# Last batch's routed rows placed into the experts' slots by 0/1 matrix products on TensorE; its scatters carry 16-byte tags

## The edit

The columns of a row are now the four tags first, then the 128 floats. The last batch's scatters carry only the 16 bytes of tags, to a view of the table with 4-float rows; the other batches' scatters are as before, but the last one of batch 2 is issued inside the tail. As soon as the first three batches' scatters are done, the 128-float parts of all slots are loaded in four DMAs ("early"), transposed on TensorE and kept as `hT_early`. For the last batch, VectorE builds for each expert a 0/1 matrix (128 tokens x 256 slots for each of four tiles, `spread`), and TensorE multiplies the batch's rows by it, four products per expert, which gives the transposed rows in their slots; VectorE adds `hT_early` (`fill`). The tags are loaded after the last scatter, in four DMAs. PSUM banks of gate, up and down are single now, ScalarE copies the down result, and VectorE weighs it in SBUF. Left out of the diff below: declarations, and a small table of slot numbers (`place_no`) made on GpSimd.

```diff
-    TOKEN, FIRST, W1, W2 = range(E, E + 4)
-    ROW = E + 4
+    TOKEN, FIRST, W1, W2 = range(4)
+    TAG = 4
+    ROW = TAG + E
     NOWHERE = 2 * N
     QT = HU * TB
     UNITS = B * G
     HALF = 16
-    PIECES = 8
-    EP = NE // PIECES
+    TARGETS = ((0, 2), (2, NE))
...
+    tag_rows = slot_rows.rearrange("s (n x) -> (s n) x", x=TAG)
...
+        hT_early = room(k_op[:, :, :, :], "ghs").bitcast(F32).rearrange("p (e s) -> p e s", s=CAP)
+        spots = (room(q_op[:, :, :, :], "ghs").bitcast(F32).rearrange("p (i t s) -> p i t s", t=TB, s=CAP),
+                 room(v_op[:, :, :, :, :], "gthc").rearrange("p (i t s) -> p i t s", t=TB, s=CAP))
...
+        GATE_BANK, UP_BANK, SLOT_BANK = 0, 1, 3
+
         def down_bank(d, k):
 
-            return 6 + d % 2 if d < SPLIT_DOWN or k == 0 else d % 2
+            return 6 if d < SPLIT_DOWN or k == 0 else 2
+
+        EARLY_BANKS = (0, 1, 6, 2)
+
+        def spot(e):
+
+            return spots[e // 2 % 2][:, e % 2, :, :]
+
+        def piece_of(e):
+            return next(i for i, (e0, e1) in enumerate(TARGETS) if e0 <= e < e1)
...
-            for i in range(2):
-                sp.wait_ge(s_scat[i], B // 2 * (16 * 2 * TB))
-            for i in range(PIECES):
-                chunks = slice(i * EP * CC, (i + 1) * EP * CC)
-                sp.dma_start(xs[:, chunks, :].rearrange("p (e c) r -> p e c r", c=CC),
-                             slot_rows.rearrange("(e p c) r -> p e c r", p=P, c=CC)[:, i * EP:(i + 1) * EP, :, :]
-                             ).then_inc(s_xs[i], 16)
+            slots_v = slot_rows.rearrange("(e p c) r -> p e c r", p=P, c=CC)
+            xs_v = xs.rearrange("p (e c) r -> p e c r", c=CC)
+            sp.wait_ge(s_scat[0], B // 2 * (16 * 2 * TB))
+            sp.wait_ge(s_scat[1], 16 * 2 * TB)
+            sp.wait_ge(pv_mm, UNITS * TB)
+            for e0 in (0, NE // 2):
+                for k in range(CC):
+                    sp.dma_start(xs_v[:, e0:e0 + NE // 2, k, TAG:ROW], slots_v[:, e0:e0 + NE // 2, k, TAG:ROW]).then_inc(s_early, 16)
+            sp.wait_ge(s_scat[1], B // 2 * (16 * 2 * TB))
+            for i, (e0, e1) in enumerate(TARGETS):
+                for k in range(CC):
+                    sp.dma_start(xs_v[:, e0:e1, k, 0:TAG], slots_v[:, e0:e1, k, 0:TAG]).then_inc(s_xs[i], 16)
...
+            def scatter(job, first=0, last=2 * TB):
+
                 b, n, t0, t1, _ = job
+                cols, to = (slice(0, TAG), tag_rows) if b == B - 1 else (slice(0, ROW), slot_rows)
                 pool.wait_ge(h2_ok, n + 1)
                 pool.wait_ge(token_ok, max(1, b))
                 pool.wait_ge(w2_ok, n + 1)
@@ -617,10 +646,12 @@
                 for k in range(2):
                     for t in range(t0, t1):
                         j = k * TB + t
+                        if not first <= j < last:
+                            continue
                         nc.gpsimd.indirect_dma_start(
-                            out=slot_rows, out_offset=bass.IndirectOffsetOnAxis(ap=dest[:, b % 2, j:j + 1], axis=0),
-                            in_=routed[:, b % 2, t, :], in_offset=None,
-                            bounds_check=SLOTS - 1, oob_is_err=False).then_inc(s_scat[b % 2], 16)
...
+                if b == B:
+                    roots(LAST_JOBS[0])
+                    scatter(JOBS[B - 2], 2 * TB - 1)
+                    tokens(B - 1)
+                    roots(LAST_JOBS[1])
+                    for step in (rows, scatter):
+                        for job in jobs:
+                            step(job)
+                    continue
                 tokens(b - 1)
                 for step in (roots, rows, scatter):
                     if step is scatter and b + 1 < B:
@@ -641,12 +681,14 @@
                     if step is scatter and b < B:
                         destinations(b - 1)
                         carry_on(b - 1)
-                    for job in jobs:
-                        step(job)
+                    if step is scatter:
+                        scatter(jobs[0], 0, 2 * TB - (b == B - 1))
+                    else:
+                        step(jobs[0])
...
-            for job in LAST_JOBS:
-                post_gap(job)
+
+            def early_slots(i):
+
+                act.wait_ge(early_t, i + 1)
+                nc.scalar.activation(hT_early[:, 2 * i:2 * i + 2, :], ps[:, EARLY_BANKS[i], :].rearrange("p (e s) -> p e s", s=CAP),
+                                     ACT.Copy).then_inc(early_ok, 1)
+
+            post_gap(LAST_JOBS[0])
+            early_slots(0)
+            early_slots(1)
+            post_gap(LAST_JOBS[1])
             nc.scalar.activation(silu_warm[:, :], root[:, 0:1], ACT.Silu)
+            early_slots(2)
+            early_slots(3)
 
             for e in range(NE):
-                act.wait_ge(slot_t, e + 1)
-                if e >= 2:
-                    act.wait_ge(up_mm, e - 1)
-                nc.scalar.activation(xT[:, e % 2, :], ps[:, e % 2, 0:CAP], ACT.Copy).then_inc(slot_ok, 1)
                 act.wait_ge(gate_mm, e + 1)
                 if e >= 2:
                     act.wait_ge(hid_ok, e - 1)
-                nc.scalar.activation(gate[:, e % 2, :], ps[:, 4 + e % 2, :], ACT.Silu).then_inc(gate_ok, 1)
+                nc.scalar.activation(gate[:, e % 2, :], ps[:, GATE_BANK, :], ACT.Silu).then_inc(gate_ok, 1)
+                for k0, k1 in ((0, CC),) if e < SPLIT_DOWN else ((k, k + 1) for k in range(CC)):
+                    act.wait_ge(dn_mm, down_count(e, k0))
+                    nc.scalar.activation(y_sb[:, e * CC + k0:e * CC + k1, :], ps[:, down_bank(e, k0), k0 * E:k1 * E
+                                                                                ].rearrange("p (k e) -> p k e", e=E), ACT.Copy
+                                         ).then_inc(y_ok, 1)
...
+            def codes(job):
+
+                _, n, t0, t1, _ = job
+                dve.wait_ge(place_mm, n + 1)
+                nc.vector.tensor_tensor(code[:, t0:t1, :], columns(job, NE).rearrange("p (t n) -> p t n", n=NE),
+                                        mask[:, t0:t1, :], ALU.mult).then_inc(code_ok, 1)
+
+            def spread(e, t0=0, t1=TB):
+
+                if e >= 4:
+                    dve.wait_ge(slot_t, e - 3)
+                wide = [P, t1 - t0, CAP]
+                nc.vector.tensor_tensor(spot(e)[:, t0:t1, :], place_no[:, None, :].broadcast_to(wide),
+                                        code[:, t0:t1, e:e + 1].broadcast_to(wide), ALU.is_equal).then_inc(spot_ok, 1)
...
-                nc.vector.tensor_copy(dest[:, b % 2, :].rearrange("p (k t) -> p k t", k=2)[:, :, t0:t1], dest_f[:, :, t0:t1]
-                                      ).then_inc(dest_ok, 1)
+                nc.vector.tensor_scalar(dest[:, b % 2, :].rearrange("p (k t) -> p k t", k=2)[:, :, t0:t1], dest_f[:, :, t0:t1],
+                                        float(ROW // TAG), None, ALU.mult).then_inc(dest_ok, 1)
...
+                codes(job)
+                if i == 1:
+                    dve.wait_ge(code_ok, 2)
+                    spread(0, job[2], job[3])
...
+                if i == 0:
+                    dve.wait_ge(code_ok, 1)
+                    spread(0, job[2], job[3])
...
-            for e in range(NE + 1):
-                if e < NE:
-                    if e % EP == 0:
-                        slot_targets(e // EP)
-                    dve.wait_ge(gate_ok, e + 1)
-                    dve.wait_ge(up_mm, e + 1)
-                    if e >= 2:
-                        dve.wait_ge(dn_mm, e - 1)
-                    nc.vector.tensor_tensor(hid[:, e % 2, :, :], ps[:, 2 + e % 2, :].rearrange("p (f s) -> p f s", s=CAP),
-                                            gate[:, e % 2, :].rearrange("p (f s) -> p f s", s=CAP), ALU.mult
-                                            ).then_inc(hid_ok, 1)
-                if e >= 1:
-                    d = e - 1
-                    dve.wait_ge(slotw_ok, d // EP + 1)
-                    for k0, k1 in ((0, CC),) if d < SPLIT_DOWN else ((k, k + 1) for k in range(CC)):
-                        dve.wait_ge(dn_mm, down_count(d, k0))
-                        cs = slice(d * CC + k0, d * CC + k1)
-                        nc.vector.tensor_tensor(y_sb[:, cs, :], ps[:, down_bank(d, k0), k0 * E:k1 * E
-                                                                   ].rearrange("p (k e) -> p k e", e=E),
-                                                slot_w[:, cs, None].broadcast_to([P, k1 - k0, E]), ALU.mult).then_inc(dn_ok, 1)
+            def fill(e):
+
+                dve.wait_ge(slot_t, e + 1)
+                dve.wait_ge(early_ok, e // 2 + 1)
+                if e >= 2:
+                    dve.wait_ge(up_mm, e - 1)
+                nc.vector.tensor_tensor(xT[:, e % 2, :], ps[:, SLOT_BANK, 0:CAP], hT_early[:, e, :], ALU.add).then_inc(slot_ok, 1)
+
+            def hidden(e):
+
+                dve.wait_ge(gate_ok, e + 1)
+                dve.wait_ge(up_mm, e + 1)
```

(159 more changed lines are left out.)

## The program it belongs to

```python
x = x + ga * attn(layernorm(x) * (1 + ca) + sa)
h = layernorm(x) * (1 + cb) + sb
logits = h @ router_w.T + router_b
top_vals, top_ids = top_k(logits, 2); top_probs = softmax(top_vals)
for e in range(8):
    tok, slot = nonzero(top_ids == e, size=CAPACITY)   # a token's choice of e
    xin = h[tok]; w = top_probs[tok, slot]
    a = xin @ W[e]; b = xin @ V[e]
    y = (a * (b * sigmoid(b))) @ W_out[e]
    out[tok] += y * w
x = x + gb * out
```

## The kernel as it stood

| | |
|---|---|
| time, median of 3 runs | 294.94 us (294.77 to 295.1) |
| profiled execution | 296.39 us, span 294.6 us |
| busy: PE / DVE / ACT / POOL | 254.3 / 222.9 / 182.4 / 135.9 us |
| chain that ended last, by engine | PE 43%, DVE 22%, issue 12%, POOL 8%, ACT 7%, DMA 6% |

### Profiler output for the unedited kernel

How to read it: one execution, slowest core, us unless ns; L and a number is a source line. 1 busy time by engine, 2 the same in 40 slices (tenths; PEclk the granted TensorE clock), 3 DMA queues, 4 the chain that set the end, 5 groups by cost and what they waited for, 6 DMA issues and landing times.

```text
span 294.6 us, 6141 instructions
## 1 busy us (share of the span) xinstructions
PE 254.3 (86%) x2155; PEld 119.9 (41%) x2155; DVE 222.9 (76%) x489; ACT 182.4 (62%) x345; POOL 135.9 (46%) x200
## 2 busy tenths in 40 slices
PE   7987889999999999999999999999978796999100
PEld 7443333322323333333323323323328696899100
DVE  4885899999999998999898999898315710465146
ACT  2557539899898797888798878688871300323000
POOL 7148699991049050364024077013178571166600
PEclk9999999999999999999999999999999997999855
DMA  7466753134541234363225437000000004011183
GB/s 205 111 176 170 197 151 95 62 132 139 183 125 55 81 130 124 134 173 142 62 59 148 129 102 220 5 3 1 4 8 21 0 17 122 27 45 44 50 304 123
DMA packets 26429, 30.05 MB, mean 102 GB/s; under 512 B 5077, under 2 KB 19859, under 8 KB 26272
## 3 DMA queue, kind: packets, MB, share of 16 engines
q1 hardware_dynamic: 22496, 25.60, 29.2%
q0 software_dynamic: 1536, 2.05, 2.3%
q10 hardware_dynamic: 2368, 2.02, 2.1%
HBM read 16.16 MB, written 14.52 MB: 104 GB/s over the span
## 4 chain that ended last, share of the span: by engine, by line
PE 43%; DVE 22%; issue 12%; POOL 8%; ACT 7%; DMA 6%; POOLq 1%; SPq 1%; ACTq 0%; DVEq 0%
PE ps L1438 14%; DVE neg_max L964 12%; PE ps L1424 10%; PE ps L1409 6%; POOL choice_rows L652 4%; POOL slot_rows L620 3%; ACT probs L806 3%; PE ps L1365 2%; DMA k_op<-k_stack 1%; PE ps L1478 1%; PE ps L1607 1%; DMA qk<-choice_rows 1%; PE ps L1451 1%; DMA x_sb<-in_L_attn_x 1%; PE ps L1465 1%
## 5 line engine op out<-in xcount | busy, mean ns | idle before, releaser
L964 DVE TENSOR_REDUCE neg_max<-ps 128x2 f32<-128x1024 f32 x128 | 151.3, 1218 | 7.4 <-PE ps L1409 6.4
L806 ACT ACTIVATE probs<-ps 128x512 f32<-128x512 f32 x232 | 126.3, 595 | 25.5 <-PE ps L1424 23.2
L1424 PE MATMUL ps<-q_op,k_op 56*128 56x512 bf16 x256 | 85.0, 384 | 1.2 <-ACT probs L806 0.9
L1438 PE MATMUL ps<-probs,v_op 128*32 128x256 f32 x1024 | 81.6, 391 | 2.9 <-ACT oT L739 1.5
L1409 PE MATMUL ps<-k_op,q_op 54*128 54x512 bf16 x256 | 70.3, 382 | 1.6 <-DMA k_op<-k_stack 1.0
L1424 PEld LDWEIGHTS ps<-q_op,k_op 56*128 56x128 bf16 x256 | 21.0, 93 | 61.5 <-ACT probs L806 43.7
L620 POOL DMA_INDIRECT slot_rows<-routed,dest x32 | 31.8, 993 | 13.5 <-issue 10.1
L1438 PEld LDWEIGHTS ps<-probs,v_op 128*32 128x32 f32 x1024 | 20.4, 108 | 39.3 <-issue 34.9
L1365 PE MATMUL ps<-ident 128*128 128x128 f32 x218 | 29.6, 292 | 4.3 <-DMA slot_rows<-routed,dest 2.2
L1365 PEld LDWEIGHTS ps<-ident 128*128 128x128 f32 x218 | 26.6, 151 | 6.8 <-issue 3.8
L652 POOL DMA_INDIRECT choice_rows<-qk_rest,back x16 | 15.6, 973 | 18.4 <-DVE slot_w L1258 15.3
(11 more groups left out here) (179 smaller groups left out, 296.1 us busy)
## 6 DMA issues: line engine op xcount, KB each, us to landing
q_op<-q_stack SPq DMA_DIRECT2D x32, 108.0 KB
k_op<-k_stack SPq DMA_DIRECT2D x32, 108.0 KB
choice_rows<-sq SPq DMA_DIRECT2D x4, 512.0 KB
q_stack<-qk_part SPq DMA_DIRECT2D x4, 384.0 KB, 2.6
k_stack<-qk_part SPq DMA_DIRECT2D x4, 384.0 KB, 2.7
slot_rows<-xn SPq DMA_DIRECT2D x2, 528.0 KB, 5.5
probs<-slot_rows SPq DMA_DIRECT2D x8, 132.0 KB, 2.8
x_sb<-in_L_attn_x SPq DMA_DIRECT2D x4, 256.0 KB, 4.4
```

Of the source, the lines that this page charges most:

```text
L806: nc.scalar.activation(probs[:, t % 2, h, :], ps[:, key_bank(n)[0], :], ACT.Exp).then_inc(exp_ok, 1)
L964: nc.vector.tensor_reduce(out=neg_max[:, n // PT % 2, n % PT:QT:PT], in_=ps[:, bank:bank + 2, :], axis=AX.X, op=ALU.max, negate=True).then ...
L1424: mm(ps[:, bank, :], k_op[rows, g, h, t * P:(t + 1) * P], q_op[rows, g, h, :], start=True, stop=True).then_inc(key_mm, 1)
L1438: last = mm(ps[32 * h:32 * h + 32, PV_BANK, cols], v_op[:, g, t, h, :], probs[:, t % 2, h, cols], start=(t == 0 and u % 2 == 0 and piece = ...
```

## Measured

Slower: a run takes 1.9% more time than it did.

| | before | after |
|---|---|---|
| median of 4 runs | 294.86 us | 300.58 us (300.12 to 301.11) |
| ratio, 95% interval | | 1.0194 (1.0169 to 1.022) |
| profiled execution, span | 296.39, 294.6 us | 300.74, 299.0 us |
| first rise product starts | 250.65 us | 243.80 us |
| from one rise to the next, in the middle | 2.84 us | 4.34 us |

The kernel became 1.9% slower. The profiled execution of the kernel before is a long one, 1.5 us above the median, so the two profiles differ by 4.4 us where the medians differ by 5.7 us; where those 1.5 us lie is not shown. The first expert starts 6.9 us earlier, and the experts then lose more than that: from first to last rise 18.9 us before, 30.4 us after.

The account below looks back on a forecast made before the run. Bound by a chain of last scatters, table load and first expert, then a full TensorE: first rise 8 to 9 us earlier, experts 7 to 8 us longer, last scatter near 274.7 against 277.57; 294.94 - 3 = 292.0 us, range 288.0 to 296.0.

Parts of the forecast that it names:

- the chain of last scatters, table load and first expert: Tail before the experts: taking the last scatter and load off the way starts the first rise 8 to 9 us earlier.
- the added work: Expert stage: each expert costs 1 us more than before, 7 to 8 us over eight.
- the 3 us: Whole kernel: the gain taken off the time before, 294.94 - 3 = 292 us, rest of the tail unchanged.
- last stretch: End of the experts: last expert ends near 273, results weighed at 273.5, last scatter starts near 274.7, against 277.57.
- The period: Time per expert on TensorE: 1.6 + 0.8 + 0.3 + 1.1 = 3.8 us, 1 us more than before.
- the product term: Placing on TensorE: four products against a 256-column matrix replace two transposes, at 0.8 us an expert.
- the 0.3 us of waiting for VectorE: Expert stage: with single banks TensorE waits some 0.3 us for VectorE's 0.69 us product.
- The start: Before the experts: early rows land at 235 to 237, codes and 0/1 matrix around 239, first rise near 242.
- a slower end: Early rows delay second-half ranks, TensorE's clock falls, VectorE stretches an expert to 4.4 us: 297 us; slower 0.17.
- VectorE's added work: Expert stage: a 0/1 matrix of 1024 elements takes 1.3 us on VectorE and fits in.
- The chain of sixteen: GpSimd's result scatters: sixteen at 1.29 us from near 253.5 end at 274.1, so GpSimd is no limit.

## Review

### Why the prediction was wrong

**The direction was missed.** Forecast was 292.0 us, about 3 us faster, within 288 to 296; measured was 300.58 us against 294.86, a ratio of 1.0194 (1.0169 to 1.022). The reasoning took the chain of last scatters, table load and first expert as worth 8 to 9 us, and the added work as worth 7 to 8 us. Those two alone leave about 1 us of gain; the other 2 of the 3 us came from a last stretch, from last rise to last result scatter, that was taken as 6.1 us where the kernel before had 8.0.

**Main cause: the float32 placing products fill TensorE for 1.73 us of every expert.** TensorE is busy without a gap from the first rise to the last at full granted clock, 30.39 us for seven periods of 4.34 us, each 1.73 rise + 1.73 placing + 0.89 down. Before, the two transposes in the place of the products took 0.22 us, an expert in the middle 2.84 us and the whole distance 18.9 us. With the same four products in bf16 the kernel took 295.16 us, 1.0012 (0.9988 to 1.0036) of the kernel before; with two of the four float32 products left out, 296.77 us.

**The step that failed** is the size of that term: "half of the 1.60 us that eight such products take, so 0.8 us". The profile's x8 in the rise group of the kernel before was read as eight products, and the 1.60 us is the row of its weight loads, where the products themselves take 1.73 us from start to start. The code issues four, two each for gate and up, and a float32 product appears as two records. The right reading was four products of 256 columns in 1.73 us, so 1.73 us for the placing, whatever else runs: an error of 0.93 us an expert. FP8 and Floating Point Precision of the Trainium skill (section TensorE Precision Notes) says that true FP32 takes four passes through the array; by that and the 0.11 us of a bf16 product (four in 0.44 us) an estimate is 0.44 us for a float32 product, and the trace agrees: 1.73 / 4 = 0.43 us.

**The period was predicted as 3.8 us and came out as 4.34 us**, less far off than the product term: the rise took 1.73 us instead of 1.60, but the 0.3 us of waiting for VectorE that the sum held is covered by the longer placing, and down took 0.89 us instead of 1.08. With the placing in bf16, or with half of it left out, this wait is really there: 1.00 us passes from the end of the rise to the start of down, and the period is 3.74 us. Over seven periods the step was 0.54 x 7 = 3.8 us too small.

**The start was nearly right.** The rows of the first three batches, loaded early, were on TensorE at 235.01 us (235 to 237 forecast), and the wait for them held up the ranks of the last batch's second half as told. The first rise was forecast for 242 and came at 243.80: the first expert's placing took 1.73 us, not 0.8, and TensorE ran at half clock (0.52 granted from 234.98 to 241.19 us), so eight transposes of the early rows took 1.94 us. The clock had not fallen in the wait for the early rows, as forecast for a slower end, but already between 230 and 232 us. In another execution with the same code ahead of the first rise, that of the kernel with two PSUM banks for gate and up, the clock was back before 239 us; the second eight transposes of the early rows took 1.07 us there, against 1.95, and the first rise came at 242.50. With the transposes of the early rows and ScalarE's copies of them moved behind the ranks the first rise came at 241.84 and the kernel took 298.82 us. So having them ahead of the ranks, which the prediction named in its sentence on a slower end, is worth about 1.8 of the 5.7 us.

**VectorE's added work was no limit, as forecast.** A 0/1 matrix of 1024 elements took 1.22 us (1.3 forecast). With four of the eight matrices cut to an eighth, VectorE did 3.5 us less between the rises and the kernel took 300.60 us. The prediction gave an expert stretched to 4.4 us by VectorE as part of its way to a slower end (297 us). The 4.34 us came close to that number by luck, since they were TensorE's.

**The last stretch was 1.5 us longer than forecast.** From last rise to last scatter 6.1 us were in the sum, 7.65 came, since GpSimd had not kept up. VectorE weighs the last expert but one only after its own last product of gate and up (276.29 us), and GpSimd still has four scatters to issue from 278.01 us. The chain of sixteen starts at 258.58 and not at 253.5: the matrices and products of the first three experts come first on VectorE, at TensorE's pace.

**The three misses add up.** 1.8 us at the start, 3.8 us of period, 1.5 us at the end: 7.1 us between 274.7 forecast and 281.84 measured for the last scatter. The forecast was 8.6 us off in all. The rest is mostly that the 3 us were counted from a profiled execution of 296.39 us and taken off a median of 294.94 us. The product term is the largest miss and not the only one. Put right alone it turns the forecast round: 292 + 7 x 0.93 = 298.5 us. But part of it is covered, as told above, and with the period as measured the sum gives 295.8 us; the rest of the way to 300.58 us is the other misses. Two PSUM banks for gate and up, the other thing that the change took away, are worth nothing here: with them back the period stayed 4.34 us and the kernel took 301.0 us. Only with bf16 products did they shorten the period (3.74 to 3.21 us), and then GpSimd's scatters set the end: 294.63 us, again the time before.

### What to carry to other kernels

Taking a DMA round trip off a chain by doing its job on an engine pays only if the engine has room in the stage that follows; here it started the experts 6.9 us earlier, once, and its replacement cost 1.5 us net for each of eight experts on the engine that was already full. Count products in the code and divide the group's time by them before a row's "xN" is used as a price: float32 products stood twice in this trace, float32 transposes and bf16 products once. And ask what the type of a 0/1 matrix product costs: the same four placing products took 1.73 us in float32 and 0.44 us in bf16.

### What the runs showed of the hardware

**A GpSimd scatter that was issued while VectorE built a 0/1 matrix took up to twice as long.** In the kernel after two result scatters of sixteen took 1.84 and 1.49 us instead of 0.97, each issued in the middle of a 1024-element VectorE operation:

```profile
260.91 1.21 DVE L1179 TENSOR_TENSOR q_op<-place_no,code 128x1024 f32<-128x1024 f32 x1
261.13 1.84 POOL L694 DMA_INDIRECT choice_rows<-qk_rest,back  x1 [0.30 <-issue]
...
265.26 1.22 DVE L1179 TENSOR_TENSOR v_op<-place_no,code 128x1024 f32<-128x1024 f32 x1
...
265.83 1.49 POOL L694 DMA_INDIRECT choice_rows<-qk_rest,back  x1 [0.30 <-issue]
```

Both ended about 0.85 us after VectorE's operation did. It is so in all 23 cases in the traces of the six kernels with whole matrices, for scatters of 16-byte tags and of 512-byte rows: one that starts in such an operation ends 0.83 to 0.85 us after it if its usual 0.97 us would have been over sooner. In two cases VectorE weighed a result right behind the matrix, again with both inputs in SBUF, and the scatter ended 0.85 us after that. A scatter that was already under way when the matrix began kept its 0.97 us (243.38 us here, with a matrix from 243.57), and so did one beside VectorE's product of gate and up, which reads one input from PSUM (267.64, beside 267.59 to 268.28). With short matrices for the last four experts the longest of the sixteen was under 1 us (all instructions of that line, ns min/median/max):

```profile
L694 POOL DMA_INDIRECT choice_rows<-qk_rest,back x16: 969/972/974, 259.1 to 282.4; - x16
```

SBUF — State Buffer of the Trainium skill (section Who interferes with whom) says that a VectorE instruction with two SBUF inputs contends with a GpSimd instruction that reads SBUF; both inputs of this operation lie in SBUF, and the traces agree for the case of an indirect scatter. The same section infers that such an instruction does not stall a DMA issued from GpSimd; these scatters were held up, and the measurement decides. In the kernel after it cost no time in all, as the kernel with short matrices was not faster. With bf16 products and two banks, where the scatters set the end, three such scatters added 1.4 us to the chain of sixteen.

**A scatter of 16 bytes a row took as long as one of 528.** But for the first one (1.08 us), the last batch's scatters took 0.97 us each, with 1.28 us from one to the next where nothing held them, before with whole rows and after with tags alone. Making them smaller saved GpSimd nothing.

**The clock fell before the long idle was over, and mostly before it began.** The windows of the kernel before and of the kernel after (columns as above: span, busy time and instructions of PE, PEld, DVE, ACT, POOL, then the granted clock):

```profile
228.00:230.00 2.00, 1.34 (x11) 1.16 (x12) 0.35 (x1) 1.16 (x3) 1.84 (x5) 1.00 0.00 0
230.00:232.00 2.00, 1.38 (x11) 1.08 (x10) 1.72 (x12) 0.77 (x2) 1.72 (x3) 1.00 0.00 0
```

```profile
228.00:230.00 2.00, 0.58 (x4) 0.52 (x4) 0.83 (x7) 0.39 (x1) 1.80 (x5) 1.00 0.04 13
230.00:232.00 2.00, 1.72 (x9) 1.38 (x10) 1.89 (x10) 0.75 (x3) 1.84 (x4) 0.67 0.77 198
232.00:234.00 2.00, 0.47 (x5) 0.38 (x5) 1.83 (x11) 0.00 (x0) 0.57 (x1) 0.50 1.13 309
```

After the change TensorE idles 1.61 us up to 230.24, because GpSimd issues batch 2's last scatter (226.89) ahead of the square roots of the second half (228.35); before, 1.01 us was the longest pause there, and the clock held at 2.4 GHz. Once down it stayed at 1.2 GHz for a while even under load: with the early rows moved, TensorE was busy for all of 232.60 to 236.38 us and was still granted 0.50, so eighteen transposes took 4.08 us where they took 2.16 in the kernel before. The pause of 1.61 us is in all seven changed kernels and the clock fell in each of them, but not at the same moment: in the execution with two of the four products left out, and in that with bf16 products and single banks, it was still full at 232 us and fell before 233, early in the long idle, although the code up to there is the same or nearly so. That the pause made the clock fall is the likeliest reading; no run took the pause away.
